# Prologue of a vision-tower layer on eight cores: the divisor's product moved ahead of the bias copies, power 0 taken as a constant, one table product moved ahead of the coefficients

## The chip, the cores and the metric

One Trainium2 chip, eight cores, no exchange between them: each core computes two of the sixteen channels. The metric is the device time of one execution in microseconds, taken on the slowest core. The median of three runs of the kernel before is 281.81 us (281.3 to 281.85).

## The reference, cut to what matters

```
dt = exp(log_dt);  w = -exp(log_w_real) + 1j * w_imag;  dtA = w * dt       # 256 rows x 64 states
Cm = (C[..., 0] + 1j * C[..., 1]) * (exp(dtA) - 1) / w
h  = 2 * real(einsum('chn,hnl->chl', Cm, exp(dtA * arange(512))))          # the state-space part
h  = layernorm(h + attention(h, ln_w, ln_b, W_in, W_out))                  # 16 heads of 32, rotary on half
h  = layernorm(h + ffn(h))                                                 # ternary weights, quantised rows
```

Only the first three lines are touched by the change, with the setup of the attention's bias beside them. A state number and its real or imaginary part make one partition (64 states x 2 = 128), a row of the 256 is a column.

## The kernel before, in words

**The powers.** exp(dtA * l) for l = 0..511 is not computed for each l. l is written as a sum of one member of each of four families of steps: v (0 to 7), u (8, 16, 24), y (32, 64, 96) and w (128, 256, 384). A table holds exp(dtA * s) for each step s: `va` the eight v powers, `fp` the nine others (later spread to `f_re` and `f_im` by DMA). Both are made in halves of 128 rows, so there are four pieces, n = 0 to 3: n even is a half of `va`, n odd a half of `fp`. A piece needs the angle of each power reduced to a turn (VectorE, `angles(n)`, L699 to L710, three instructions), its sine or cosine (ScalarE, `sines(n)`, L527 to L530), and the product with the decay (VectorE, `powers(n)`, L712 to L718). The decays are the exponentials of rho times the step, one ScalarE instruction per step for all 256 rows, 17 in all (L517 to L519). The first of them, and the first column of each half of `va`, belongs to power 0, which is 1 for the real part and 0 for the imaginary one.

**The coefficients.** (exp(dtA) - 1) / w is made by a chain on GpSimd: |w|^2 (L596 to L598), 2 - 2 tanh and its product with |w|^2 (L602, L603), whose reciprocal VectorE takes (L751), then L605 to L615, `chain(0)` for the first half of the rows (L619 to L632), its multiplication with C (`conjugates`, L389 to L409, ended by `s_c`), and `chain(1)` for the second half. VectorE's `coefficients(g)` (L720 to L727) then makes the w family of a quarter of the rows, for which it waits for `s_c` and for the spread tables. TensorE swaps real and imaginary parts of these (L478) and ScalarE takes them out of PSUM (L536).

**The state products.** Eight steps k of 32 rows. In each, VectorE multiplies the v powers with the u powers (L742 to L749), GpSimd multiplies the coefficients with the y powers (L640 and L642), ScalarE copies (L569, L570), and TensorE contracts them (L506) when all of these are there.

**Beside these**, the attention's weights are prepared. GpSimd copies the four layer-norm bias columns to 128 columns each (`bias_columns`, L229 to L232) after their DMA has landed; TensorE multiplies them with W_in (`bias_products`, L239), ScalarE copies the result out (L307) and squares the weights (L220), TensorE sums the norms in step 1 (L227) and VectorE goes on with them (L247).

**The order.** Each engine's order is the order in which the code is written; between engines there are semaphores. `s_pool` counts GpSimd's chain (`COEFFICIENTS` = 5 is reached behind L603, and L750 waits for it), `s_exp` the exponentials, `s_sin` the sines, `s_pow` the products, `s_load` three early loads: steps, the column constants `cols` and C. SyncE issues all loads at the start in this order: log_dt, parameters, matrices, steps, cols, C, layer-norm weight and bias, W_in in four parts, W_out; later it issues the spreading of `fp` to `f_re` and `f_im` when both pieces of a half are done (L446), and the loads of the ternary weights when the place of the attention weights is free (behind L290 and L297). In the attention stage, L154 begins the mean of one of the three ternary weights, behind the sums of their absolute values.

VectorE's order around the change (L750 to L760):

```
dve.reciprocal(rec, w2).then_inc(s_rec, 1)      # behind s_pool >= COEFFICIENTS
angles(0)
angles(1)
powers(0)
powers(1)
angles(2)
angles(3)
coefficients(0)
powers(2)
powers(3)
```

Of the kernel before, what the change touches and what calls it, by code (L numbers as in the profile page):

```python
# [14 lines left out]
ALU = mybir.AluOpType  # L15
ACT = mybir.ActivationFunctionType
# [3 lines left out]
P = 128  # L20
CHANNELS, S, D = 16, 256, 512
# [12 lines left out]
NV, NU = 8, LA // 8  # L34
# [5 lines left out]
def shape_constants():  # L40

    n = np.arange(P)
    ident = np.eye(P)
    swap = np.zeros((P, P))
    dup_re = np.zeros((P, P))
    dup_im = np.zeros((P, P))
    e, o = n[0::2], n[1::2]
    swap[o, e], swap[e, o] = -1, 1
    dup_re[e, e], dup_re[e, o] = 1, 1
    dup_im[o, e], dup_im[o, o] = 1, 1  # L50
    mats = np.stack([ident, swap, dup_re, dup_im, -swap], 1)
    steps = np.concatenate([np.arange(NV), NV * np.arange(1, NU), LA * np.arange(1, NY), LA * NY * np.arange(1, NW)])
    cols = np.zeros((P, 5))
    cols[0::2, 0] = 0.25
    cols[:, 1] = cols[:, 0] * TWO_PI * (1 - 2.0 ** -22)
    cols[0::2, 2], cols[1::2, 2] = 1.0, -1.0

    rot = DH // 2
    inv_freq = (1.0 / np.float32(10000.0) ** (np.arange(0, rot, 2, dtype=np.float32) / np.float32(rot))).astype(np.float32)
    ang = (np.arange(S, dtype=np.float32)[:, None] * inv_freq[None, :]).astype(np.float32)  # L60
    cos = np.cos(ang.astype(np.float64)).reshape(TT, P, rot // 2).transpose(1, 0, 2)
    sin = np.sin(ang.astype(np.float64)).reshape(TT, P, rot // 2).transpose(1, 0, 2)
    rope = np.stack([cos, -sin, sin], 1)
    one_hot = np.zeros((HEADS, HEADS, S))
    one_hot[np.arange(HEADS), np.arange(HEADS)] = 1.0
    return {
        "c_mats": mats.astype(np.float32),
        "c_steps": np.broadcast_to(steps, (P, len(steps))).astype(np.float32).copy(),
        "c_cols": cols.astype(np.float32),
        "c_rope": rope.astype(np.float32),  # L70
        "c_ident16": ident.astype(np.float16),
        "c_onehot": one_hot.astype(np.float16),
    }
# [241 lines left out]
def s4d_phase(nc, ps, X, mats, io, weights, attn, first_norm, spare, spare_too):  # L315
# [9 lines left out]
    NF = (NU - 1) + (NY - 1) + (NW - 1)  # L325
# [4 lines left out]
    with ExitStack() as ctx:  # L330
# [3 lines left out]
        def sem(name):  # L334
            return ctx.enter_context(nc.semaphore(name))


        va, rounds = sb("va", [P, S, NV]), sb("rounds", [P, S // 2, NV])
# [4 lines left out]
        s_par, s_load, s_dve, s_act, s_exp, s_sin = sem("s_par"), sem("s_load"), sem("s_dve"), sem("s_act"), sem("s_exp"), sem("s_sin")  # L343
        s_pow, s_dup, s_dup_out, s_coef, s_pool, s_rec = (sem(n) for n in ("s_pow", "s_dup", "s_dup_out", "s_coef", "s_pool", "s_rec"))
# [14 lines left out]
        fp, c1, c2, over_f, over_e = slices(spare, [S * NF, S * B, S * B, S * NF, S * NF])  # L359
        fp, ef = (x.rearrange("p (h l) -> p h l", l=NF) for x in (fp, over_e))  # L360
        c1, c2 = (x.rearrange("p (h c) -> p h c", c=B) for x in (c1, c2))
        l1, l2 = sb("l1", [P, HG, NW - 1, B]), sb("l2", [P, HG, NW - 1, B])
        ev = va
# [9 lines left out]
        phase_v = ps[:, 0:2, :].rearrange("p b (h l) -> p (b h) l", l=NV)  # L373
        phase_f = ps[:, 5:8, :].rearrange("p b f -> p (b f)")[:, 0:S // 2 * NF].rearrange("p (h l) -> p h l", l=NF)
# [6 lines left out]
        th, ang, rho, sin_, half, tanh_, turn, al, den, rec, w1, w2, w3, w4 = sm  # L381
# [38 lines left out]
        for k in range(STEPS):  # L420
            first = len(moves) if k else 0
# [13 lines left out]
        with nc.Block() as block:  # L435
# [75 lines left out]
            def _(act):  # L511
# [3 lines left out]
                act.activation(tanh_, rho, ACT.Tanh, scale=0.5).then_inc(s_act, 1)  # L515

                for n, count in enumerate(counts):  # L517
                    dst = ev[:, :, n] if n < NV else ef[:, :, n - NV]
                    act.activation(dst, rho, ACT.Exp, scale=float(count)).then_inc(s_exp, 1)  # L519
                act.wait_ge(s_dve, ANGLES)  # L520
                act.activation(sin_, ang, ACT.Sin).then_inc(s_act, 1)
                act.activation(half, ang, ACT.Sin, scale=0.5).then_inc(s_act, 1)
# [2 lines left out]
                act.wait_ge(s_load, 3 * 16)  # L525

                def sines(n):  # L527
                    ph = (phase_v, phase_f)[n % 2]
                    act.wait_ge(s_dve, ANGLES + TABLES * (n + 1))
                    act.activation(ph, ph, ACT.Sin, scale=-TWO_PI * (1 - 2.0 ** -22), bias=cols[:, 1:2]).then_inc(s_sin, 1)  # L530

# [28 lines left out]
                for k in range(STEPS):  # L560
                    h, b = slice(k * HC, k * HC + HC), k % 2
# [27 lines left out]
            def _(pool):  # L589
                ch = Chain(pool, s_pool)  # L590
                L = ch.link
                tt, ts = pool.tensor_tensor, pool.tensor_scalar
# [3 lines left out]
                L(tt(den, al, al, ALU.mult))  # L596
                L(tt(w1, wi, wi, ALU.mult))
                L(tt(den, den, w1, ALU.add))  # L598
                attn.bias_columns(pool)

                pool.wait_ge(s_act, 2)
                L(ts(w1, tanh_, -2.0, 2.0, ALU.mult, ALU.add))  # L602
                L(tt(w2, den, w1, ALU.mult))  # L603
                assert ch.n == COEFFICIENTS
                L(ts(w3, tanh_, 4.0, 0.0, ALU.mult, ALU.add))  # L605
                L(tt(w3, w3, den, ALU.mult))
                L(ts(w1, w1, 2.0, 0.0, ALU.mult, ALU.add))
# [52 lines left out]
            def _(dve):  # L660
                ch = Chain(dve, s_dve)
                L = ch.link
                tt, ts, stt = dve.tensor_tensor, dve.tensor_scalar, dve.scalar_tensor_tensor
# [35 lines left out]
                def angles(n):  # L699

                    h = slice(n // 2 * HALF, (n // 2 + 1) * HALF)
                    ph, k, first, width = ((phase_v, rounds[:], 0, NV), (phase_f, fp[:, h], NV, NF))[n % 2]
                    if n >= 2:

                        dve.wait_ge(s_pow, n - 1)
                    shape = [P, HALF, width]
                    L(tt(ph, turn[:, h].unsqueeze(2).to_broadcast(shape), steps[:, first:first + width].unsqueeze(1).to_broadcast(shape), ALU.mult))
                    L(ts(k, ph, cols[:, 0:1], MAGIC, ALU.add, ALU.add))
                    L(stt(out=ph, in0=k, scalar=-MAGIC, in1=ph, op0=ALU.add, op1=ALU.subtract))
                    assert ch.n == ANGLES + TABLES * (n + 1)  # L710

                def powers(n):  # L712

                    h = slice(n // 2 * HALF, (n // 2 + 1) * HALF)
                    table, ph, decay, exps = ((va, phase_v, ev, NV), (fp, phase_f, ef, NV + NF))[n % 2]
                    dve.wait_ge(s_exp, exps)
                    dve.wait_ge(s_sin, n + 1)
                    tt(table[:, h], ph, decay[:, h], ALU.mult).then_inc(s_pow, 1)  # L718

                def coefficients(g):  # L720

                    h = slice(g * HG, (g + 1) * HG)
                    dve.wait_ge(s_spread, 4 * 16 * (1 + ((g + 1) * HG > HALF)))
                    dve.wait_ge(s_c, 1 + ((g + 1) * HG > HALF))
                    L(tt(l1[:], ga[:, h, 0:B].unsqueeze(2).to_broadcast(wshape), f_re[:, h, W].unsqueeze(3).to_broadcast(wshape), ALU.mult))
                    L(tt(l2[:], c1[:, h].unsqueeze(2).to_broadcast(wshape), f_im[:, h, W].unsqueeze(3).to_broadcast(wshape), ALU.mult))
                    tt(ga[:, h, B:].rearrange("p h (w c) -> p h w c", c=B), l1[:], l2[:], ALU.add).then_inc(s_coef, 1)  # L727
# [27 lines left out]
                powers(1)  # L755
                angles(2)
                angles(3)
                coefficients(0)
                powers(2)
                powers(3)  # L760

                dve.wait_ge(s_pow, 4)
# [1384 lines left out]
```

## Time and profile before

| | |
|---|---|
| median of three runs | 281.81 us |
| the profiled execution | 281.57 us |
| its span, slowest core (core 4) | 279.8 us |
| spans of the eight cores | 275.1 to 279.8 us |
| VectorE busy | 221.0 us, 79% of the span |
| GpSimd busy | 181.4 us, 65% |
| ScalarE busy | 183.9 us, 66% |
| TensorE matmuls busy | 190.5 us, 68% |
| loads of the attention's W_in | 4 of 768 KB, 10.4 us from issue to landing |

The span runs from the first to the last instruction of a core; the profiled execution's time is 1.8 us longer than the span of its slowest core. PE is TensorE, DVE VectorE, ACT ScalarE, POOL GpSimd. A line L154 is line 154 of the kernel. Several engines are busy for two thirds to four fifths of the span, so no share alone tells what the first 45 us are bound by; their order in time does.

### The profile page before, as it was taken

What the parts mean: (1) busy time and instruction counts of PE and PEld (TensorE: products, weight loads), DVE (VectorE), ACT (ScalarE), POOL (GpSimd) and SP (SyncE); (2) the same over time, 40 slices, a digit from 0 to 9 for tenths busy, and PEclk for the clock granted to TensorE, in tenths of its full rate; (3) what the DMA queues carried; (4) which work ended last, traced back from release to release, by engine and by line L of the source; (5) the groups of instructions that cost most, each with busy time, mean ns of one, the idle gap of its engine ahead of it and who ended that gap; (6) DMA issues with size and microseconds to landing.
All of it is one profiled execution on the core that took longest, in us unless ns stands there. A gap on an engine that the chain in (4) does not pass through costs nothing. (4 is left out here: it accounts for less than half of the span.)

```text
span 279.8 us, 5410 instructions; the slowest of 8 cores (275.1 to 279.8 us)
## 1 busy us (share of the span) xinstructions
PE 190.5 (68%) x2062; PEld 100.0 (36%) x2062; DVE 221.0 (79%) x369; ACT 183.9 (66%) x252; POOL 181.4 (65%) x327
## 2 busy tenths in 40 slices
PE   0297248454533779667994997918948977979871
PEld 0142116323332334443541464504424423444430
DVE  3699998999697227977689697789487888798983
ACT  2977584060993493989596769557644599787730
POOL 2688997579754008977585897778772686763600
PEclk9999557975755579996898699975979979999998
DMA  6982140000066706390000764500000000001012
GB/s 148 295 317 101 69 165 12 2 2 2 20 217 210 190 0 205 96 282 20 0 0 2 276 186 165 202 0 2 0 2 1 0 1 2 0 0 40 1 39 75
DMA packets 7514, 23.42 MB, mean 84 GB/s; under 512 B 1584, under 2 KB 1584, under 8 KB 6320
## 3 DMA queue, kind: packets, MB, share of 16 engines
q1 hardware_dynamic: 7488, 23.08, 25.8%
q8 instruction: 16, 0.26, 0.4%
q14 instruction: 10, 0.08, 0.1%
HBM read 19.67 MB, written 1.05 MB: 74 GB/s over the span
## 5 line engine op out<-in xcount | busy, mean ns | idle before, releaser
L1900 PE MATMUL ps<-w,wi_hi 128*128 128x512 f16 x128 | 30.7, 395 | 2.8 <-DVE f_vb L2022 1.1
L164 ACT ACTIVATE slot<-slot,w_inv 128x2048 f32<-128x2048 f32 x12 | 23.4, 1994 | 9.3 <-DVE w_inv L160 9.3
L506 PE MATMUL ps<-w 128*32 128x32 f32 x512 | 13.4, 229 | 19.6 <-DVE w L749 10.8
L1843 POOL TENSOR_TENSOR f_u3b<-f_vb,wi_hi 128x512 f32<-128x512 f32 x15 | 19.2, 1289 | 9.7 <-ACT f_q3b L1920 5.2
L1020 PE MATMUL ps<-wi_lo,xT_hi 128*128 128x512 f16 x48 | 21.0, 437 | 0.0
L506 PEld LDWEIGHTS ps<-w 128*32 128x32 f32 x512 | 12.5, 141 | 23.8 <-issue 14.7
L1019 PE MATMUL ps<-wi_hi,xT_hi 128*128 128x512 f16 x48 | 20.9, 436 | 0.0
L1900 PEld LDWEIGHTS ps<-w,wi_hi 128*128 128x128 f16 x128 | 12.5, 101 | 19.4 <-ACT wi_hi L1575 2.7
L1351 DVE TENSOR_REDUCE mneg<-ps 128x4 f16<-128x1024 f32 x16 | 18.8, 1213 | 0.2 <-PE ps L1080 0.2
L1246 ACT ACTIVATE PT<-ps 128x1024 f32<-128x1024 f32 x16 | 15.5, 1021 | 5.1 <-PE ps L1144 5.1
L142 ACT ACTIVATE w<-slot 128x2048 f16<-128x2048 f32 x8 | 15.2, 1904 | 4.2 <-DMA slot<-L_ffn_w 4.2
L640 POOL TENSOR_TENSOR w<-ga,f_re 128x768 f32<-128x768 f32 x8 | 14.0, 1752 | 5.6 <-DVE ga L727 4.9
L1368 DVE RECIPROCAL cf<-ps 128x256 f32<-128x256 f32 x8 | 14.0, 1752 | 4.0 <-PE ps L1133 2.5
L239 PE MATMUL ps<-slot,lnb_b 128*128 128x512 f32 x24 | 13.5, 730 | 5.4 <-DMA slot<-L_attn_W_in 5.4
L1144 PE MATMUL ps<-QT,KT 112*128 112x256 f16 x64 | 11.5, 333 | 5.4 <-ACT PT L1246 3.7
L1358 DVE SCALAR_TENSOR_TENSOR qk<-ps,unq,qkv_bias 128x512 f32<-128x512 f32 x8 | 5.9, 750 | 11.6 <-PE ps L1022 11.5
L946 POOL TENSOR_TENSOR key_sums<-PT 128x512 f32<-128x512 f32 x8 | 11.6, 1476 | 4.2 <-ACT PT L1246 4.2
L1123 PE MATMUL ps<-PT,V 128*32 128x256 f32 x128 | 11.2, 478 | 4.6 <-DVE cf L1370 4.6
L478 PE MATMUL ps<-ga,mats 128*128 128x512 f32 x8 | 7.3, 1016 | 9.7 <-DVE ga L727 9.7
L1080 PE MATMUL ps<-KT,QT 96*128 96x256 f16 x64 | 10.0, 291 | 5.4 <-DVE mneg L1351 4.8
L1022 PE MATMUL ps<-wi_hi,xT_lo 128*128 128x512 f16 x48 | 13.6, 411 | 0.0
L1939 ACT ACTIVATE f_gate<-ps,f_d 128x512 f32<-128x512 f32 x16 | 10.8, 678 | 4.1 <-PE ps L1900 4.1
(301 smaller groups left out, 635.7 us busy)
## 6 DMA issues: line engine op xcount, KB each, us to landing
slot<-L_ffn_w SPq DMA_DIRECT2D x12, 1024.0 KB, 6.9
slot<-L_attn_W_in SPq DMA_DIRECT2D x4, 768.0 KB, 10.4
f_re<-w SPq DMA_DIRECT2D x4, 288.0 KB, 2.7
f_im<-w SPq DMA_DIRECT2D x4, 288.0 KB, 3.1
slot<-L_attn_W_out SPq DMA_DIRECT2D x1, 1024.0 KB, 14.6
wi_hi<-L_ffn_g SPq DMA_DIRECT2D x1, 1024.0 KB, 7.5
out<-X SPq DMA_DIRECT2D x4, 256.0 KB, 2.0
small<-s4d_c SPq DMA_DIRECT2D x1, 512.0 KB, 5.2
```

The costliest lines, as they stand in the source:

```text
L142: act.activation(self.out(w, i if w == 1 else 0), self.piece(i), ACT.Abs, accum_out=self.sums[:, self.QUARTERS * w + i:self.QUARTERS * w + ...
L164: act.activation(self.piece(i), self.piece(i), ACT.Tanh, scale=self.inv[:, w:w + 1]).then_inc(self.squashed, 1)
L506: ins = pe.matmul(ps[QUADRANT * e:QUADRANT * (e + 1), bank, col + lo:col + NY * NB], r1[:, b, hh].rearrange("p u v -> p (u v)"), src[:, hh ...
L640: tt(t1[:, b, :, 1:], ga[:, h, :].unsqueeze(2).to_broadcast(tshape), f_re[:, h, Y].unsqueeze(3).to_broadcast(tshape), ALU.mult).then_inc(s ...
L1019: pe.matmul(out, ah(k), bh(k), start=(k == 0), stop=False)
L1020: pe.matmul(out, ah(k), bl(k), start=False, stop=False)
L1022: ins = pe.matmul(out, al(k), bh(k), start=False, stop=(k == KD - 1))
L1246: act.activation(PT[:, y % 4].rearrange("p h k q -> p h (k q)"), ps[:, PAIRS[pr], :], ACT.Exp, scale=SCALE).then_inc(a_exp, 1)
L1351: dve.tensor_reduce(mneg[:, j % 2, 4 * (j // 2):4 * (j // 2) + 4], ps[:, PAIRS[j % 2], :].rearrange("p b (h k) -> p (b h) k", h=2), AX.X, ...
L1368: dve.reciprocal(cf[:, g % 2, :], ps[:, bank, S:2 * S]).then_inc(a_inv, 1)
L1843: pool.tensor_tensor(u3[:, cols], v[:, cols], g3[:, cols], ALU.mult).then_inc(K["f_u3"], 1)
L1900: ins = pe.matmul(ps[:, 2 * i + j % 2, :], qT[:, t, i, k, :], wT[:, k, 512 * j:512 * j + 512], start=(k == 0), stop=(k == KD - 1))
```

## The change

Three edits in the state-space prologue. GpSimd's L602 and L603 come before `bias_columns` and no longer behind it. The exponential of step 0 is left out; in its place, behind the exponential of step 7, ScalarE writes column 0 of `va` for all 256 rows from a constant column (1 on even partitions, 0 on odd ones), after a wait for the three early loads, and the semaphore counts stay as they were. VectorE's angles and products and ScalarE's sines of a `va` piece then take seven columns of each row and not eight. Last, VectorE's `powers(2)` comes before `coefficients(0)` and not behind it.

```diff
+    cols[0::2, 3] = 1.0
...
                 for n, count in enumerate(counts):
-                    dst = ev[:, :, n] if n < NV else ef[:, :, n - NV]
-                    act.activation(dst, rho, ACT.Exp, scale=float(count)).then_inc(s_exp, 1)
+                    if count:
+                        dst = ev[:, :, n] if n < NV else ef[:, :, n - NV]
+                        act.activation(dst, rho, ACT.Exp, scale=float(count)).then_inc(s_exp, 1)
+                    if n == NV - 1:
+
+                        act.wait_ge(s_load, 3 * 16)
+                        act.copy(va[:, :, 0], cols[:, 3:4].to_broadcast([P, S])).then_inc(s_exp, 1)
...
-                    ph = (phase_v, phase_f)[n % 2]
+                    ph = (phase_v[:, :, 1:], phase_f)[n % 2]
...
                 L(tt(den, den, w1, ALU.add))
-                attn.bias_columns(pool)
-
                 pool.wait_ge(s_act, 2)
                 L(ts(w1, tanh_, -2.0, 2.0, ALU.mult, ALU.add))
                 L(tt(w2, den, w1, ALU.mult))
                 assert ch.n == COEFFICIENTS
+                attn.bias_columns(pool)
...
-                    ph, k, first, width = ((phase_v, rounds[:], 0, NV), (phase_f, fp[:, h], NV, NF))[n % 2]
+                    ph, k, first, width = ((phase_v[:, :, 1:], rounds[:, :, 1:], 1, NV - 1), (phase_f, fp[:, h], NV, NF))[n % 2]
...
-                    table, ph, decay, exps = ((va, phase_v, ev, NV), (fp, phase_f, ef, NV + NF))[n % 2]
+                    table, ph, decay, exps = ((va[:, h, 1:], phase_v[:, :, 1:], ev[:, h, 1:], NV), (fp[:, h], phase_f, ef[:, h], NV + NF))[n % 2]
...
-                    tt(table[:, h], ph, decay[:, h], ALU.mult).then_inc(s_pow, 1)
+                    tt(table, ph, decay, ALU.mult).then_inc(s_pow, 1)
...
+                powers(2)
                 coefficients(0)
-                powers(2)
                 powers(3)
```

## Rows read from the trace of the kernel before

**Rows 1.** VectorE's timeline, core 4: start us, duration us, engine, line, operation [idle before].

```profile
10.46 0.29 DVE L695 TENSOR_SCALAR small<-small 128x256 f32<-128x256 f32 x1
...
12.46 1.75 DVE L751 RECIPROCAL small<-small 128x256 f32<-128x256 f32 x1 [1.71 <-POOL small L603]
14.13 1.21 DVE L707 TENSOR_TENSOR ps<-small 128x1024 f32<-128x1024 f32 x1
...
33.34 0.56 DVE L725 TENSOR_TENSOR l<-ga,f_re 128x384 f32<-128x384 f32 x1
...
34.66 0.69 DVE L727 TENSOR_TENSOR ga<-l 128x384 f32<-128x384 f32 x1
35.28 1.21 DVE L718 TENSOR_TENSOR va<-ps,va 128x1024 f32<-128x1024 f32 x1
...
37.79 0.96 DVE L742 TENSOR_TENSOR w<-ps,f_re 128x768 f32<-128x768 f32 x1
...
44.54 0.16 DVE L247 TENSOR_REDUCE norm<-ps 128x1 f32<-128x4 f32 x1 [1.06 <-PE ps L227]
```

**Rows 2.** GpSimd timeline, core 4.

```profile
9.86 1.29 POOL L232 COPY lnb_b<-attn_ln 128x128 f32<-128x128 f32 x4 [2.36 <-DMA attn_ln<-L_attn_ln_b]
11.12 0.40 POOL L602 TENSOR_SCALAR small<-small 128x256 f32<-128x256 f32 x1
11.60 0.73 POOL L603 TENSOR_TENSOR small<-small 128x256 f32<-128x256 f32 x1
...
14.37 1.55 POOL L610 TENSOR_TENSOR small<-small 128x256 f32<-128x256 f32 x1 [0.23 <-DVE small L751]
...
31.80 0.73 POOL L409 TENSOR_TENSOR w<-w 128x256 f32<-128x256 f32 x1
...
39.40 1.55 POOL L642 TENSOR_TENSOR first_of_third<-gb,f_im 128x768 f32<-128x768 f32 x1
```

**Rows 3.** ScalarE timeline, core 4.

```profile
7.96 3.90 ACT L519 ACTIVATE va<-small 128x256 f32<-128x256 f32 x8
...
16.04 1.28 ACT L521 ACT_TABLE_LOAD   x1
...
18.09 0.42 ACT L524 ACTIVATE small<-small 128x256 f32<-128x256 f32 x1
...
37.52 0.59 ACT L536 COPY gb<-ps 128x512 f32<-128x512 f32 x1 [0.80 <-PE ps L478]
```

**Rows 4.** TensorE timeline, core 4.

```profile
12.47 13.50 PE L239 MATMUL ps<-slot,lnb_b 128*128 128x512 f32 x24 [5.38 <-DMA slot<-L_attn_W_in]
...
41.21 0.33 PE L506 MATMUL ps<-w 128*32 128x32 f32 x8 [3.73 <-POOL first_of_third L642]
```

**Rows 5.** Busy time by stretch, core 4: stretch, length, then each engine, clock, DMA share, GB/s.

```profile
47.00:70.00 23.00, 10.98 (x396) 6.92 (x395) 21.90 (x32) 7.45 (x14) 17.15 (x10) 0.77 0.01 2
```

**Rows 6.** Timeline of all engines around 64 us, core 4.

```profile
64.35 3.40 POOL L297 TENSOR_TENSOR wi_lo<-slot,wi_hi 128x1536 f16<-128x1536 f32 x1
64.83 3.33 DVE L727 TENSOR_TENSOR ga<-l 128x384 f32<-128x384 f32 x1
```

**Rows 7.** Span and mean granted clock by core.

```profile
core 3: 275.1 us, clock 0.847
core 4: 279.8 us, clock 0.840
```

**Rows 8.** TensorE timeline in the attention stage, core 4.

```profile
127.82 2.17 PE L1080 MATMUL ps<-KT,QT 96*128 96x256 f16 x8 [1.72 <-DVE mneg L1351]
...
134.84 1.03 PE L1080 MATMUL ps<-KT,QT 96*128 96x256 f16 x8
```

**Rows 9.** VectorE timeline, core 3, L247 and the first two L154.

```profile
44.53 0.16 DVE L247 TENSOR_REDUCE norm<-ps 128x1 f32<-128x4 f32 x1 [1.06 <-PE ps L227]
...
98.22 0.15 DVE L154 TENSOR_REDUCE w_total<-ps 128x1 f32<-128x4 f32 x1
...
130.36 0.15 DVE L154 TENSOR_REDUCE w_total<-ps 128x1 f32<-128x4 f32 x1
```

**Rows 10.** VectorE timeline, core 4, the first two L154.

```profile
100.04 0.16 DVE L154 TENSOR_REDUCE w_total<-ps 128x1 f32<-128x4 f32 x1 [1.46 <-PE ps L149]
...
135.57 0.15 DVE L154 TENSOR_REDUCE w_total<-ps 128x1 f32<-128x4 f32 x1
```

## The prediction

> **What bounds the kernel now.** The change lies in the first 40 us, and the chain of waits that ended last was followed back only over the closing stage. So I read the timelines of the four engines on the slowest core, core 4, one after the other, each for what it waited for.
>
> VectorE has two holes. Its angle chain ends at 10.75 us; then it idles 1.71 us until L751, the reciprocal, which waited for GpSimd's L603 [rows 1]. The second hole is 1.06 us before L247, for which TensorE was late [rows 1]. Between them stand four half tables, each with three instructions for the angles and one for the product, of 1024 or 1152 columns, and the first coefficients (L725 to L727) at 33.34 us.
>
> GpSimd shows why L603 is late. It was free at 7.50 us (9.86 less 2.36 of idling) until L232, the copies of the layer-norm bias, whose DMA was the last thing to come [rows 2]. Only behind those copies stand L602 and L603, though their own input, the tanh, comes ahead of the exponentials, which start at 7.96 us [rows 3]: it was there by about 8.1 us. From L610 on GpSimd works without a real gap until L409 ends at 32.53 us, runs the second half's chain, and ends its first pair of products (L640, L642) at 40.95 us [rows 2]. TensorE's first block of state products, L506, starts at 41.21 us after 3.73 us of idling for exactly that L642 [rows 4]. L247 stands behind TensorE's next moves and norms. So up to 44.5 us the path is GpSimd's, from L610 through L642, then TensorE, then VectorE; VectorE's own work is ready before it. From L247 on VectorE carries the time: from 47 to 70 us it is busy for 21.90 of 23 us [rows 5].
>
> **Part 1: the divisor ahead of the bias columns.** L602 (0.40 us) and L603 (0.73 us) [rows 2] now need only the tanh: 8.1 + 0.40 + 0.08 issue + 0.73 gives 9.3 us. The bias DMA landed at 9.86 us, so L232 starts where it did and ends at 11.15 us; if the pair is slowed by 0.5 us it still ends near the landing. Who waits for the bias copies is TensorE's L239, which starts at 12.47 us for its own weights [rows 4]; that cover is 12.47 - 11.15 = 1.3 us wide, and beyond it each microsecond would move ScalarE's bias copies. The reciprocal then follows the angle chain: it starts near 10.80 us, 1.66 us earlier.
>
> One cost is not in the trace: L602 and L603 now run beside VectorE's angle chain. Below it is nothing. Above it is the sum of both, 1.13 us, if VectorE stood still for all of it. A nearer row: one L727 of 384 columns, for which L725 of the same size takes 0.56 us [rows 1], took 3.33 us where GpSimd's 3.40 us L297 had begun 0.48 us before it [rows 6], so a VectorE instruction can stand for the rest of a GpSimd one. VectorE's chain has gaps and some of its instructions read less, so I take 0.5 us: reciprocal at 11.3 us, 1.2 us earlier. The Trainium skill, page "SBUF — State Buffer", section "Who interferes with whom", says that a VectorE instruction with two SBUF inputs and a GpSimd instruction that reads SBUF exclude each other, whichever begins first keeping the port to its end. By that rule, which speaks against this edit, the VectorE term is the upper end; the trace agrees in L727.
>
> GpSimd's own gain: with the bias copies done at 11.15 us, L605 to L607, of the kinds of L602 and L603 (0.40, 0.73 and 0.40 us and three issue gaps), end near 12.9 us instead of a little ahead of L610's 14.37, and the reciprocal, at 11.3 + 1.75, is done at 13.0 us. L610 can start about 13.05 us instead of 14.37, 1.3 us earlier. L610 took 1.55 us against 0.73 us for the like L603 because L707 was running beside it [rows 1, 2]; there are four such multiplications by 256-column operands in SBUF (two tables, two halves), each lengthening one GpSimd instruction by about 0.8 to 1.0 us. They are still four, only struck at other places. If the first strikes L607 or L610, the rest is alike: the gain of GpSimd at L409 lies between 1.0 us (every strike at its fullest, one a little worse than now) and 1.6 us (the first table's strikes are shorter by 0.12 us each and one falls well). I take **1.3 us**, L409 ending at 31.2 us. ScalarE's squared half-sine is done at 18.51 us [rows 3]; GpSimd asks for it, behind the same six instructions as now, near 19.1 us, so it does not gate, with 0.6 us to spare.
>
> **Part 2: power 0 as a constant.** VectorE's first-table instructions shrink from 1024 to 896 columns, four per half. From 768 columns in 0.96 us (L742) and 1024 in 1.21 us (L707) [rows 1] a column costs about 1 ns, 0.125 us per instruction, 0.5 us per half, 1.0 us in all on VectorE. The row of seven in eight could be slower than a flat one; bounds are 0 and 1.0 us, and I take 1.0, since VectorE's rate in these rows is set by columns. ScalarE's sine loses 0.1 us twice, beside other work. ScalarE trades an exponential (0.49 us each, eight in 3.90) [rows 3] for a copy of the same 256 columns, which waits for three early loads; it comes at about 11.5 us, and VectorE, which waits for the same loads, shows no wait for them at 14.13 us. Cost nothing. If the copy needed a table of its own, two loads of 1.28 us [rows 3] would come; copies such as L536 follow the sines without one [rows 3], so I leave that at nothing.
>
> The first table's sines stand behind the squared half-sine on ScalarE and stay at 18.5 us; the second table's follow VectorE and move with it.
>
> **Part 3: the third table's product ahead of the coefficients.** VectorE reaches this place at 33.34 - 1.2 - 1.0 = 31.1 us. Its sines are ready: ScalarE needs to wait for the bias products only until about 26 us (L239 starts at 12.47 and runs 13.50) [rows 4], so it is done before 29 us. The product (like L707, 1.2 us less an eighth) covers 31.1 to 32.2 us, which hides GpSimd's end of L409 at 31.2. The coefficients then end near 34.2 us instead of 35.35 [rows 1]. TensorE's swap and the evacuation L536 followed after 2.17 us, ending 38.11 [rows 3]; now that is 36.9 us. GpSimd's L642 of the first step wants it at 39.40 - 1.3 = 38.1 us [rows 2]. Covered by 1.2 us; without this cover each microsecond of late coefficients would be one of L642. Order alone is thus worth nothing, and removes a VectorE wait of 0.1 us that would have been hidden.
>
> **The sum.** VectorE gains 1.2 + 1.0 = 2.2 us up to its first state step, at 37.79 us now [rows 1]. GpSimd gains 1.3 us and is what ends last at TensorE's L506. So the idle time before L247 grows from 1.06 to about 2 us, and L247 moves from 44.54 to 43.2 us. All that comes later follows VectorE from there. The profiled execution took 281.57 us with a span of 279.8, and the median of the runs shown is 281.81. Against its own time: 281.57 - 1.3 = 280.27; carried to the median, 281.81 - 1.3 = **280.5 us**. A change of 0.2%, 0.56 us, is about what a measurement can tell from none.
>
> **The rivals.**
> *VectorE carries all of its gain.* If GpSimd's strikes fall well (L613 or the copies between two of them), the gain is 2.2 us, 279.6; with half of core 4's later lag of 1.8 us shed besides, 278.7. For it: cores 3 and 4 were alike at 44.5 us and yet stood 1.8 us apart at the first L154, 5.2 us at the second, and 4.7 us at the end [rows 1, 7, 9, 10]: the lag is not of this stretch and may fall otherwise. Against: L506 waited for L642 and nothing else.
>
> *Absorbed.* GpSimd's gain shrinks below 0.56 us, as L602 and L603 are held up and each strike costs 1.0 us instead of 0.9, or the transfers of the later weights, which all eight cores wait for at L154, come at their own time. Then 281.5 us. Against: the kernel issues those transfers behind VectorE's L290, which moves along. For: the first L154 of core 4 is 1.8 us behind core 3's with the same start [rows 9, 10].
>
> *Slower, by the granted clock.* TensorE's scores (L1080) took 2.17 us for eight behind 1.72 us of idling, and 1.03 us for eight 7 us later [rows 8]: the lower level of 1.2 GHz and the upper one of 2.4. How often a block of the attention falls behind such a pause depends on how the engines meet. Between the two L154 core 4 took 35.5 us and core 3 32.1 us for the same work [rows 9, 10]. If the slowest core of the changed kernel loses half of that 3.4 us anew, it is 281.81 - 1.3 + 1.7 = 282.2 us, with the whole 283.9, in the middle 283.0. It decides from 1.3 us on. Against: core 4's course is already in the time now, so a further loss needs more pauses than the slowest core has, and the mean clocks of cores 3 and 4 are close, 0.847 and 0.840 [rows 7].
>
> The Trainium skill's rule above, taken to its worst (1.13 us for VectorE), leaves VectorE a gain of 1.5 us and GpSimd 1.0 us, which is 280.8 us and inside the forecast.
>
> **How the numbers follow.** The forecast, a gain of 0.6 to 2.0 us, has 0.52; its own range is 279.8 to 281.2. VectorE's whole gain or better, 0.16. Absorbed, 0.19. Slower, 0.13. So faster by over 0.2% is 0.52 + 0.16 = 0.68, within it 0.19, slower 0.13. The range runs from the full gain with the lag shed, 278.7, to the lower half of the slower case, 282.4; outside lies about 0.07 above and as much below and between estimates.
>
> **What would show it.** Right: L603 ends by 10.2 us, before the angle chain; L751 has nearly no idle time before it and starts at 10.8 to 11.7; L707 of the first table has 128x896 and near 1.09 us; L409 ends at 30.9 to 31.5; the first L642 ends near 39.7 and L506 still names it; L247 starts near 43.2 with about 2 us of idle time; L725 follows an L718 without waiting. Wrong: a table load beside the copy; the product of seven columns in eight at 1.2 us or more; L239 waiting for L232; L642 named as waiting for L536; or L247 earlier by 1.3 us while the first or second L154 on the slowest core is not, which would put the result in the transfers or the clock.

## The result, and the profile after

Over 22 runs of each the median fell from 281.83 to 280.83 us. The ratio, formed over the executions in which neither half of the cores ran longer at a lower granted clock, is 0.9962, 95% interval 0.9945 to 0.998: 1.07 us faster, 0.6 to 1.5 us. Forecast was 1.3 us. The profiled execution of the changed kernel took 279.76 us; its slowest core is core 3. The change adds lines, so that L751 of before is L756 now, L603 is L607, L610 is L615, L409 is L410, L707 is L712, L642 is L647, L506 is L507 and L247 is L248.

Spans of the changed kernel:

```profile
core 3: 277.9 us, clock 0.847
core 4: 277.0 us, clock 0.839
```

Cores 3 and 4 have changed places at the end (compare [rows 7]); which core is slowest is not decided in the stretch that was changed. To compare kernels there, I count from the start of the first decay product (L682 before, L687 now), which moves by some tenths with the arrival of the first loads. On core 4 before it started at 7.18 us, on core 3 after at 7.40.

VectorE's timeline of the changed kernel, core 3:

```profile
7.40 0.42 DVE L687 SCALAR_TENSOR_TENSOR small<-small,ps 128x256 f32<-128x256 f32 x1 [1.79 <-PE ps L463]
...
9.05 0.92 DVE L696 SCALAR_TENSOR_TENSOR small<-small 128x256 f32<-128x256 f32 x1
...
11.60 1.75 DVE L756 RECIPROCAL small<-small 128x256 f32<-128x256 f32 x1
13.27 1.07 DVE L712 TENSOR_TENSOR ps<-small 128x896 f32<-128x896 f32 x1
...
16.70 1.87 DVE L712 TENSOR_TENSOR ps<-small 128x1152 f32<-128x1152 f32 x1
...
22.75 1.36 DVE L723 TENSOR_TENSOR w<-ps,w 128x1152 f32<-128x1152 f32 x1 [0.21 <-ACT ps L536]
...
32.23 1.09 DVE L723 TENSOR_TENSOR va<-ps,va 128x896 f32<-128x896 f32 x1
33.24 0.60 DVE L730 TENSOR_TENSOR l<-ga,f_re 128x384 f32<-128x384 f32 x1
...
43.39 0.16 DVE L248 TENSOR_REDUCE norm<-ps 128x1 f32<-128x4 f32 x1 [1.11 <-PE ps L228]
```

The second L707 of the kernel before, core 4:

```profile
17.95 1.59 DVE L707 TENSOR_TENSOR ps<-small 128x1152 f32<-128x1152 f32 x1
```

The idle time ahead of the reciprocal is gone and L712 has 896 columns in 1.07 us, as told. But L696 took 0.92 us (its like, L691, took 0.43 before), the second L712 took 1.87 us (1.59 before), and the second product, L723 of 1152 columns, found its sines 0.21 us late. The idle time ahead of L248 is 1.11 us; it has not grown to 2.

GpSimd's timeline of the changed kernel, core 3, against [rows 2]:

```profile
8.45 0.42 POOL L606 TENSOR_SCALAR small<-small 128x256 f32<-128x256 f32 x1 [0.88 <-ACT small L516]
8.95 0.73 POOL L607 TENSOR_TENSOR small<-small 128x256 f32<-128x256 f32 x1
9.88 1.50 POOL L233 COPY lnb_b<-attn_ln 128x128 f32<-128x128 f32 x4 [0.20 <-DMA attn_ln<-L_attn_ln_b]
...
13.51 1.41 POOL L615 TENSOR_TENSOR small<-small 128x256 f32<-128x256 f32 x1 [0.32 <-DVE small L756]
...
16.61 0.72 POOL L618 TENSOR_TENSOR small<-small 128x256 f32<-128x256 f32 x1
17.43 1.39 POOL L619 TENSOR_SCALAR small<-small 128x256 f32<-128x256 f32 x1
...
24.22 1.12 POOL L399 TENSOR_SCALAR small<-small 128x128 f32<-128x128 f32 x1
...
28.20 1.66 POOL L408 TENSOR_TENSOR w<-small 128x256 f32<-128x256 f32 x1
...
30.69 0.72 POOL L410 TENSOR_TENSOR w<-w 128x256 f32<-128x256 f32 x1
...
38.25 1.55 POOL L647 TENSOR_TENSOR first_of_third<-gb,f_im 128x768 f32<-128x768 f32 x1
```

L607 ends at 9.68 us, the bias copies follow their DMA at 9.88, L615 starts at 13.51 (14.37 before). Four instructions are still lengthened beside an L712: L615 (1.41 for 0.73), L619 (1.39 for 0.41), L399 (1.12 for 0.37), L408 (1.66 for 0.67). L410 ends at 31.41, L647 at 39.80.

ScalarE's and TensorE's timelines of the changed kernel, core 3, against [rows 3, 4]:

```profile
11.41 0.67 ACT L525 COPY va<-small 128x256 f32<-128x256 f32 x1
...
37.45 0.59 ACT L542 COPY gb<-ps 128x512 f32<-128x512 f32 x1 [1.42 <-PE ps L479]
```

```profile
12.91 13.21 PE L240 MATMUL ps<-slot,lnb_b 128*128 128x512 f32 x24 [5.61 <-DMA slot<-L_attn_W_in]
...
40.06 0.33 PE L507 MATMUL ps<-w 128*32 128x32 f32 x8 [2.64 <-POOL first_of_third L647]
```

The constant column costs ScalarE 0.47 us to the next start and brings no table load. L240 still waits for its own weights. L507 still waits for GpSimd's L647. But the swapped pair left ScalarE at 38.04 us (L542), only 0.21 us before L647 took it up.

The same for all cores and all kernels of this study. Medians over the eight cores, in us from the start of the first decay product: `rec` start of the reciprocal, `conj` end of GpSimd's last conjugate product of the first half, `step` VectorE's first state step, `pair` end of the swapped pair on ScalarE, `gps` end of GpSimd's first pair of state products (L642), `norm` start of the norms' reduction (L247).

```
            rec   conj   step   pair    gps   norm
before     5.16  25.23  30.48  30.81  33.63  37.24
changed    4.17  23.99  29.15  30.60  32.39  35.98
p1         4.17  24.29  29.52  29.84  32.71  36.30
p2         5.08  24.88  30.02  30.47  33.30  36.89
p3         5.27  25.33  30.59  32.04  33.81  37.37
p12        4.17  23.99  29.11  29.56  32.41  36.00
ddve       4.17  24.00  30.14  30.62  32.40  36.50
dpool      4.17  24.80  29.11  30.57  33.42  37.01
dcoef      4.17  24.05  30.25  31.70  33.33  36.92
early      2.60  23.95  29.07  29.53  32.37  35.96
lnfirst    4.73  24.80  30.05  30.37  33.21  36.76
ahead      3.30  23.79  31.42  31.88  33.50  37.75
turnps     4.01  21.76  28.02  29.47  31.09  34.69
turnps12   4.01  21.75  27.94  28.39  30.17  34.25
```

In the changed kernel `norm` is 1.26 us earlier, `gps` 1.24 and `step` 1.33. The sizes alone do not tell which of the two `norm` follows; the cores and the experiments do. On six of the eight cores of the changed kernel `norm` lies between 35.95 and 36.08, while the time has an interval of several tenths of a per cent. So the mechanism is read from the marks, and the time only confirms where it can.

The two others, cores 1 and 6, reach `norm` at 36.64 and 36.70, although their `step` is early (28.78 and 28.81): `norm` followed GpSimd there and not VectorE. GpSimd's timeline of the changed kernel, core 1, shows why:

```profile
10.82 1.20 POOL L233 COPY lnb_b<-attn_ln 128x128 f32<-128x128 f32 x4 [1.04 <-DMA attn_ln<-L_attn_ln_b]
...
13.41 1.25 POOL L612 TENSOR_SCALAR small<-small 128x256 f32<-128x256 f32 x1
...
17.16 1.73 POOL L618 TENSOR_TENSOR small<-small 128x256 f32<-128x256 f32 x1
```

There the DMA of the layer-norm bias came at 10.82 us instead of 9.88. The copies ended later, and L612, which is through before VectorE's first L712 on the other cores, fell beside it and took 1.25 us for 0.41 (beside the second L712 it was L618 there, 1.73 us for 0.72, and L619 went free). The wait that the change took out of the divisor's way thus still stands in GpSimd's chain, behind the divisor, with 0.3 us of slack (the idle time ahead of L615 on core 3).

### The profile page after: what moved, and what is told of

Same layout as the page of the kernel before. It is cut to its first block and busy times, and to the rows that moved or that the text cites. A ratio compares the mean times of both kernels' runs of the same rounds, so it can differ in the third digit from the quotient of the medians.

```text
span 277.9 us, 5411 instructions; the slowest of 8 cores (273.7 to 277.9 us)
## 1 busy us (share of the span) xinstructions
PE 187.8 (68%) x2062; PEld 99.1 (36%) x2062; DVE 222.0 (80%) x369; ACT 184.0 (66%) x252; POOL 182.0 (65%) x327
## 5 line engine op out<-in xcount | busy, mean ns | idle before, releaser
L507 PE MATMUL ps<-w 128*32 128x32 f32 x512 | 13.8, 231 | 20.4 <-DVE w L754 12.2
L507 PEld LDWEIGHTS ps<-w 128*32 128x32 f32 x512 | 12.7, 142 | 24.4 <-issue 15.3
L1024 PE MATMUL ps<-wi_hi,xT_hi 128*128 128x512 f16 x48 | 20.2, 420 | 0.0
L1025 PE MATMUL ps<-wi_lo,xT_hi 128*128 128x512 f16 x48 | 20.0, 417 | 0.0
L240 PE MATMUL ps<-slot,lnb_b 128*128 128x512 f32 x24 | 13.2, 718 | 5.6 <-DMA slot<-L_attn_W_in 5.6
L645 POOL TENSOR_TENSOR w<-ga,f_re 128x768 f32<-128x768 f32 x8 | 12.4, 1552 | 5.4 <-DVE ga L732 4.9
L479 PE MATMUL ps<-ga,mats 128*128 128x512 f32 x8 | 7.3, 1017 | 10.2 <-DVE ga L732 10.2
```

Source lines behind the costliest of these rows:

```text
L240: ins = pe.matmul(self.ps[:, 2 + n, :], self.lnb_b[:, k, :], self.wi[:, k, n * D:(n + 1) * D], start=(k == 0), stop=(k == KD - 1))
L507: ins = pe.matmul(ps[QUADRANT * e:QUADRANT * (e + 1), bank, col + lo:col + NY * NB], r1[:, b, hh].rearrange("p u v -> p (u v)"), src[:, hh ...
L1024: pe.matmul(out, ah(k), bh(k), start=(k == 0), stop=False)
L1025: pe.matmul(out, ah(k), bl(k), start=False, stop=False)
```

## The experiments

The marks are those of the table. A ratio is the time over that of the kernel before, taken beside it, with its 95% interval. Two theories stood against each other. G: GpSimd's chain, from the product with the reciprocal to L642, is what ends last, and its gain is the kernel's gain. V: VectorE's own gain is.

**The three parts, each alone, and the first two together.** p1 is the kernel before with

```diff
-                attn.bias_columns(pool)
-
                 pool.wait_ge(s_act, 2)
                 L(ts(w1, tanh_, -2.0, 2.0, ALU.mult, ALU.add))
                 L(tt(w2, den, w1, ALU.mult))
                 assert ch.n == COEFFICIENTS
+                attn.bias_columns(pool)
```

> Part 1 alone: the two products of the divisor ahead of the bias copies, nothing else changed. Theory G (the path is GpSimd's chain from L610 to its first pair of products): this part carries the whole gain. From the first decay product (L682) to the norms' reduction (L247) 1.2 to 1.4 us less than the kernel before, time 280.6 to 281.0 where the kernel before has 281.8. Rival V (VectorE's own work carries the gain): only the reciprocal's 0.9 us of lead arrives, and the constant column's share is missing, so about 0.8 of 1.35 us.

Measured: `norm` 0.94 us earlier, ratio 0.9961 (0.993 to 0.9993). GpSimd's `conj` moved by 0.94 us as well. This part carries three quarters of the gain, not all of it. That is nearer to V's 0.8 us than to G's 1.2 to 1.4, so this run does not decide between the two.

p2 is the changed kernel with that edit and the order of the coefficients undone, so that the constant column alone is left.

> Part 2 alone: power 0 as a constant column, nothing else changed. Theory G: VectorE reaches its first state step 0.7 to 1.0 us earlier, but GpSimd's chain starts with the reciprocal where it did, so the norms' reduction moves by 0 to 0.2 us and the time by less than 0.2 us. Rival V: the norms' reduction 0.7 to 1.0 us earlier and the time 0.3% shorter.

Measured: `norm` 0.35 us earlier, ratio 0.9995 (0.997 to 1.002). More than G's 0 to 0.2 us and less than V's 0.7: `conj` itself came 0.35 us earlier, though the reciprocal started only 0.08 us earlier. The angle product of 896 columns holds GpSimd back about 0.12 us less, twice (1.42 for 1.55 us and 1.12 for 1.22 us on core 3 of p2 and core 4 of before). `norm` moved with `gps` (0.33 us) and less than `step` (0.46 us), as if the column paid through GpSimd.

p3 is the kernel before with

```diff
                 angles(3)
+                powers(2)
                 coefficients(0)
-                powers(2)
                 powers(3)
```

> Part 3 alone: the third table's product ahead of the first coefficients. In the kernel before GpSimd's last conjugate product ends at 32.53 us, 0.8 us before VectorE wants it, so nothing waits less; the coefficients end 1.1 us later and with them the swapped pair that GpSimd's L642 needs. That pair was ready at 38.1 us and wanted at 39.4. Theory G: 0 at the norms' reduction with the pair at 39.2, barely in time; time within 0.2 us. Rival C (the coefficients' way over TensorE and ScalarE is already limiting): 0.3 to 1.0 us later.

Measured: `pair` 1.23 us later, `gps` 0.18 and `norm` 0.13 us later, ratio 0.9992 (0.9964 to 1.0021). Some 0.1 us of that stood in the reciprocal and in `conj` already, ahead of the edit. The pair was barely covered, as G says.

p12 is the changed kernel with that order back.

> The changed kernel without part 3, coefficients back ahead of the third table's product. Theory G: norms' reduction as in the changed kernel within 0.1 us, since GpSimd's products stay last; the swapped pair leaves ScalarE about 1.0 us earlier than the changed kernel's, 37.0 and not 38.0 us. Time that of the changed kernel within 0.3 us. Rival C: 0.3 us or more faster than the changed kernel.

Measured: `norm` 36.00 against 35.98, `pair` 29.56 against 30.60, ratio 0.9947 (0.9921 to 0.9972), which overlaps with the changed kernel's. By the marks parts 1 and 2 are the whole gain; part 3 gives nothing, and eats 1.0 us of the pair's cover.

**Which engine's work ends last.** Three kernels add work to the changed one. ddve:

```diff
                 coefficients(0)
+                L(dve.reciprocal(rounds[:, :, 1:2], rounds[:, :, 1:2]))
                 powers(3)
```

> The changed kernel with one more VectorE instruction, a reciprocal of 128 columns of a table that is no longer needed (about 0.95 us), between the first coefficients and the fourth table's product; nothing reads its result. Theory G: VectorE's first state step comes 0.95 us later, the idle time ahead of the norms' reduction shrinks from 1.1 to about 0.2 us, and the reduction does not move. Rival V: it moves by 0.9 us and the time with it.

Measured: `step` 0.99 us later, `norm` 0.52 us later; ratio 0.9969 (0.9919 to 1.0018). G foretold 0 and V 0.9, and neither came. The row for L507 in ddve's TensorE timeline, core 4, tells why:

```profile
40.71 0.33 PE L507 MATMUL ps<-w 128*32 128x32 f32 x8 [3.16 <-DVE w L754]
```

TensorE's first block now waits for VectorE's L754, the third instruction of the first state step; so it does on six of the eight cores. The idle time of 1.1 us ahead of L248 is not VectorE's slack; the slack is the distance between the end of L754 (39.48 us in the changed kernel, core 3) and the start of L507 (40.06), about half a microsecond. Of 0.99 us added, it hid 0.47.

dpool does one GpSimd product twice (and raises the count that the chain is to reach by one):

```diff
                 L(tt(al_n, al, w1, ALU.mult))
+                L(tt(al_n, al, w1, ALU.mult))
```

> The changed kernel with L618, a GpSimd product of 256 columns (0.73 us, with its gap 0.81), done twice in a row. Theory G: GpSimd's last conjugate product, its first pair of state products and the norms' reduction all come 0.8 us later (0.5 to 1.1, as the chain then meets VectorE's two-input multiplications at other places); the idle time ahead of the reduction grows from 1.1 to 1.9 us. Rival V: the reduction stays.

Measured: `conj` 0.81, `gps` 1.03, `norm` 1.03 us later, ratio 1.0019 (0.9965 to 1.0073). On core 3 the idle time ahead of the reduction grew:

```profile
44.28 0.16 DVE L248 TENSOR_REDUCE norm<-ps 128x1 f32<-128x4 f32 x1 [2.17 <-PE ps L228]
```

`step` did not move later (29.11). GpSimd's chain is what ends last, with VectorE half a microsecond behind it; V falls.

dcoef puts ddve's instruction between `powers(2)` and `coefficients(0)`.

> The changed kernel with the same 0.95 us VectorE instruction, placed ahead of the first coefficients. The swapped pair left ScalarE at 38.04 us and GpSimd took it up at 38.25, so by the theory the cover is 0.2 us: the pair comes 0.95 us later, GpSimd waits 0.7 us for it, and the norms' reduction moves by 0.7 us. Had the cover been the 1.2 us of the prediction, the reduction would not move.

Measured: `pair` 1.10, `gps` 0.94, `norm` 0.94 us later, ratio 1.0068 (1.0021 to 1.0114). GpSimd in dcoef, core 3:

```profile
39.19 1.55 POOL L647 TENSOR_TENSOR first_of_third<-gb,f_im 128x768 f32<-128x768 f32 x1 [0.88 <-ACT gb L542]
```

The wait that the prediction looked for in the changed kernel, and held for 1.2 us away, is there after 0.2 us. The time does not fit the mark: `norm` is 0.32 us earlier than in the kernel before, yet the ratio lies above 1. What came in between lies behind 45 us and stays open; only the mark is read here.

**An earlier start of the chain.** early is p12 with the reciprocal moved behind L696 and the bias copies moved behind L612 (the lines that go away at the old places are left out here):

```diff
                 L(stt(out=ang, in0=turn, scalar=-p1, in1=th, op0=ALU.mult, op1=ALU.add))
+                dve.wait_ge(s_pool, COEFFICIENTS)
+                dve.reciprocal(rec, w2).then_inc(s_rec, 1)
...
                 L(ts(w1, w1, 2.0, 0.0, ALU.mult, ALU.add))
+                attn.bias_columns(pool)
```

> The changed kernel without part 3, with VectorE's reciprocal moved into the angle chain, behind its first three-term reduction (L696), and GpSimd's bias copies moved behind L612. The chain's results are wanted by ScalarE only at 16 us, so its delay costs nothing. Theory G: the reciprocal is done 1.5 us earlier, GpSimd's first product with it starts at about 13.1 us and not 13.5, ahead of VectorE's first multiplication and not blocked by it; last conjugate product 0.4 to 1.1 us earlier, norms' reduction as much, time 279.6 to 280.4. Rival V: VectorE's total is the same, so nothing moves.

Measured: the reciprocal 1.57 us earlier, `norm` 0.02 us; ratio 0.9961 (0.9925 to 0.9996). GpSimd in early, core 3:

```profile
11.59 1.69 POOL L233 COPY lnb_b<-attn_ln 128x128 f32<-128x128 f32 x4
13.26 1.60 POOL L615 TENSOR_TENSOR small<-small 128x256 f32<-128x256 f32 x1
```

L615 no longer waited for anything, but VectorE's first L712 had begun 0.09 us before it, and it took 1.60 us where it takes 0.73 alone. The reciprocal's 1.57 us were never to be had: in the changed kernel GpSimd had waited only 0.32 us for it (L615's idle time). L615 started 0.25 us earlier and took 0.19 us longer than the 1.41 us of the changed kernel. The expectation of 0.4 to 1.1 us was wrong.

lnfirst is the kernel before with the two small loads of the layer norm issued ahead of C's 512 KB (and no longer behind it; that part is left out here):

```diff
                 sp.dma_start(cols, io["c_cols"]).then_inc(s_load, 16)
+                for i, name in enumerate(("L0_attn_ln_w", "L0_attn_ln_b")):
+                    sp.dma_start(attn.ln[:, i, :], io[name]).then_inc(attn.ln_loaded, 16)
                 sp.dma_start(craw, io["s4d_c"]).then_inc(s_load, 16)
```

> The kernel before with one difference: the two small loads of the layer-norm weight and bias are issued ahead of the load of C and not behind it. If L602 and L603 were late because the bias copies waited for their transfer, the copies start at about 7.6 us in the 0.9 us in which GpSimd has no work, the divisor's product ends near 10.1 us and the reciprocal follows VectorE's angle chain as in the changed kernel. Theory G: norms' reduction 0.9 to 1.2 us earlier than in the kernel before, like part 1 alone, and time 0.3% to 0.4% shorter. Rival: the small transfers come late wherever they are issued, or C now comes too late for VectorE; then nothing is gained.

Measured: reciprocal 0.43, `norm` 0.48 us earlier, ratio 0.9953 (0.9921 to 0.9984). Half of the expected at the marks, though the copies did start early: at 7.2 to 7.7 us on six cores, at 8.15 and 8.32 on cores 2 and 3. GpSimd and VectorE in lnfirst, core 1:

```profile
9.18 0.77 POOL L603 TENSOR_TENSOR small<-small 128x256 f32<-128x256 f32 x1
...
10.58 0.78 POOL L606 TENSOR_TENSOR small<-small 128x256 f32<-128x256 f32 x1
```

```profile
9.40 0.83 DVE L692 SCALAR_TENSOR_TENSOR small<-small 128x256 f32<-128x256 f32 x1
...
10.80 0.70 DVE L694 TENSOR_SCALAR small<-small 128x256 f32<-128x256 f32 x1
...
12.03 1.75 DVE L751 RECIPROCAL small<-small 128x256 f32<-128x256 f32 x1
```

The divisor's product (L603) ended at 9.95 us and the reciprocal waited for nothing. What held it was VectorE's own angle chain, which now ran beside GpSimd's products and took 4.73 us from the decay product, for 3.57 on core 4 of the kernel before.

ahead is the changed kernel with lnfirst's order of the loads, the bias copies back ahead of the divisor's products, early's reciprocal inside the angle chain, the constant column behind the squared half-sine, and part 3 undone.

> The changed kernel with the loads of the layer norm ahead of C, the bias copies back ahead of the divisor's products, the reciprocal inside the angle chain, the constant column written behind the squared half-sine, and coefficients ahead of the third table's product. Theory G: GpSimd's first product with the reciprocal starts near 12.0 us and not 13.5; ScalarE's squared half-sine, then done at 18.3 us, becomes its gate, so the last conjugate product comes 0.5 to 1.1 us earlier than in the changed kernel. From 0.5 us on VectorE's own first state step is what TensorE waits for, so the norms' reduction comes 0.4 to 0.7 us earlier, and the time is about 0.5 us under the changed kernel's. Rival: the blocking between the two engines takes it back; no difference.

Measured: `norm` 1.77 us later than in the changed kernel, 0.51 later than before; ratio 0.9963 (0.9932 to 0.9993). A miss at the mark. One cause is a row of its VectorE timeline, core 3:

```profile
11.49 1.75 DVE L695 RECIPROCAL small<-small 128x256 f32<-128x256 f32 x1 [2.60 <-POOL small L605]
```

The bias copies waited for their DMA until 9.21 us, so the divisor came late, and the reciprocal, now in the middle of VectorE's chain, held everything behind it for 2.60 us. In early the same reciprocal followed without a gap, as the products stood ahead of the copies. The other cause shows on core 2, where the reciprocal followed without a gap too (2.59 us behind the decay product) and `step` was still at 30.17, for 29.07 in early:

```profile
13.62 0.70 DVE L698 TENSOR_SCALAR small<-small 128x256 f32<-128x256 f32 x1
14.36 0.77 DVE L699 TENSOR_SCALAR small<-small 128x256 f32<-128x256 f32 x1
```

Behind the reciprocal VectorE's chain ran beside GpSimd's products and L697 to L699 took 0.84, 0.70 and 0.77 us, for 0.42, 0.29 and 0.29 in early. The time did not follow the mark here, and these runs don't show why. The part behind 45 us is uneven: `norm` of the changed kernel, p12 and early agrees within 0.04 us, and yet the first L154 of core 4, where they agree as well, starts at 99.85, 100.61 and 97.34 us.

**What lengthens the instructions.** turnps is the changed kernel with one line:

```diff
         th, ang, rho, sin_, half, tanh_, turn, al, den, rec, w1, w2, w3, w4 = sm
+        turn = ps[:, 7, 512 - S:512]
```

> The changed kernel with one difference: the tile of turns (256 columns) lies in PSUM and not in SBUF, so that L712 and L696 to L698 have only one input in SBUF. The four lengthenings of GpSimd's chain beside L712 (1.41 for 0.73, 1.39 for 0.41, 1.12 for 0.37, 1.66 for 0.73 us) cost 3.3 us, and GpSimd's part in flight costs VectorE 0.5 us at each of two L712 and 0.5 us at L696. If the two exclude each other on SBUF inputs, all this goes: GpSimd waits for ScalarE's squared half-sine (18.7 us) instead, its last conjugate product comes 2.0 to 2.7 us earlier, and VectorE's first state step 1.0 to 1.6 us. Then the order of part 3 is what limits: the swapped pair leaves ScalarE near 36.7 us and GpSimd waits for it, so L507 and the norms' reduction gain about 0.5 to 0.9 us. If the lengthening had another cause, nothing moves.

Measured, against the changed kernel: `conj` 2.23 us earlier, `step` 1.13, `norm` 1.29 us, more than the 0.5 to 0.9 expected; ratio to the kernel before 0.9947 (0.9898 to 0.9995). turnps12 has the coefficients ahead of the third table's product besides.

> The same with part 3 undone: coefficients ahead of the third table's product. The coefficients and the swapped pair come 1.0 us earlier, GpSimd does not wait for them, and VectorE's own first state step is what TensorE waits for last. Norms' reduction 1.2 to 1.6 us earlier than in the changed kernel, 0.5 to 0.9 us earlier than with part 3 kept; time 279.2 to 279.8 us where the changed kernel has 280.8. If the order of part 3 were worth nothing here too, both would be alike.

Measured: `pair` 1.08 us and `norm` 0.44 us earlier than in turnps, `norm` 1.73 us earlier than in the changed kernel and 2.99 than before; ratio 0.9905 (0.9858 to 0.9953). The order was worth a little less than the 0.5 us expected, the whole a little more than the 1.6. Its VectorE timeline, core 3:

```profile
8.97 0.42 DVE L697 SCALAR_TENSOR_TENSOR small<-ps,small 128x256 f32<-128x256 f32 x1
...
16.23 1.37 DVE L713 TENSOR_TENSOR ps<-ps,small 128x1152 f32<-128x1152 f32 x1
```

its GpSimd timeline:

```profile
13.04 0.73 POOL L616 TENSOR_TENSOR small<-small 128x256 f32<-128x256 f32 x1 [0.37 <-DVE small L757]
...
16.27 0.41 POOL L620 TENSOR_SCALAR small<-small 128x256 f32<-128x256 f32 x1
...
18.60 0.45 POOL L629 TENSOR_TENSOR small<-small 128x128 f32<-128x128 f32 x1 [1.43 <-issue]
...
23.43 0.37 POOL L400 TENSOR_SCALAR small<-small 128x128 f32<-128x128 f32 x1
...
26.66 0.67 POOL L409 TENSOR_TENSOR w<-small 128x256 f32<-128x256 f32 x1
```

and TensorE's first block:

```profile
38.05 0.33 PE L508 MATMUL ps<-w 128*32 128x32 f32 x8 [3.16 <-DVE w L755]
```

With one input of L713 (L712 of the changed kernel) in PSUM, L616 takes 0.73 us, L620 and L400 0.41 and 0.37, L409 0.67; and the other way round, L697 takes 0.42 us and the second L713 1.37. GpSimd even idles 1.43 us ahead of L629. The row names no releaser; the code waits there for the squared half-sine, which left ScalarE at 18.47 us, 0.13 us before. So these lengthenings, on both engines, hang on both inputs of the VectorE instruction lying in SBUF. Where they still do, the lengthening stays: beside the coefficients (L731 to L733) three GpSimd products of 128 columns take 0.65 us for 0.45. But two inputs are not the whole story, as L694 of lnfirst and L698 and L699 of ahead are lengthened with a single SBUF input.

In turnps GpSimd's L648 waited 0.89 us for the swapped pair (core 3): there the order of part 3 costs 0.44 us at `norm`. In turnps12 that is gone, and the block waits for VectorE's L755. By the marks this is the fastest version of the study. By the time it is clearly faster than the kernel before; its interval just overlaps with that of the changed kernel, and widely with that of turnps.

## Why the prediction was right, and where its steps were off

The direction, the place and nearly the size were right: 1.3 us forecast at L247, 1.26 measured there, 1.07 us (0.6 to 1.5) in the time. Step by step:

*What bounds the kernel* held: dpool moved the reduction with GpSimd's work, and L507 names L647. *Part 1, the divisor*: L607 ended at 9.68 us inside the predicted 10.2, and the reciprocal came 0.99 us earlier for 1.2 (0.5 us of what is missing to the ideal 1.66 is L696, at 0.92 us for 0.43). The clash with the angle chain was taken at 0.5 us, and was 0.6 (from the decay product to its end the chain took 4.2 us, for 3.6 before). p1 gives this part 0.94 us of the path. *GpSimd's gain* of 1.3 us at L409: 1.24 by the medians. The DMA of the bias was taken as landing where it did on core 4; its spread over the cores (start of the copies up to 10.46 us on core 2 before, 10.82 on core 1 after) was not in the sum, and it costs cores 1 and 6 some 0.7 us.

*Part 2* was right on VectorE only by the shortened instructions: 0.39 us less from the first L712 to the second, 0.13 us in the product, and as much in the other half. It was taken at 1.0 us net, and 0.34 us arrived: VectorE reached the first state step 1.33 us earlier in all, not 2.2. What failed is a term left at nothing, VectorE's own standing still beside GpSimd: the two L712 of 1152 columns grew from 1.59 and 1.61 to 1.87 and 1.88 us, since they began 0.09 and 0.07 us after a GpSimd product and no longer 0.35 and 0.34 us after it, and had to stand for the rest of it. Another 0.13 us went into the wait for ScalarE's sine ahead of the second product. That GpSimd gains from a shorter VectorE instruction stood in the bounds only; p2 measured 0.35 us.

*Part 3* was costed at nothing, and p12 shows nothing. But its cover was mis-sized: 1.2 us predicted, 0.2 us measured, because the coefficients followed VectorE's smaller gain, and came at 33.24 us instead of 32.2 (0.2 us of this is the later start of this execution). That the edit cost nothing was luck, by 0.2 us: by dcoef, with the coefficients 0.2 us later still this edit would have begun to cost.

*The sum's side remark* that the idle time before L247 would grow to 2 us was wrong: it stayed at 1.1 us, since VectorE gained no more than GpSimd. The prediction also read all of that idle time as VectorE's slack; the slack is 0.5 us (ddve).

*The rivals.* VectorE carrying all of its gain fell with dpool, ddve and cores 1 and 6 of the changed kernel. Absorbed fell with the time's interval, whose lower end is just its bound of 0.56 us. No further loss by the clock shows on the two cores that the prediction looked at: their mean clocks are 0.847 and 0.839 on cores 3 and 4, and the time gained what L247 gained within its interval. What part of the 1.07 us comes from later stages can't be told from these runs.

The Trainium skill's rule, page "SBUF — State Buffer", section "Who interferes with whom", that two SBUF inputs on VectorE and a reading GpSimd instruction exclude each other, whichever comes first keeping the port, is borne out by turnps12 in both directions, with 1.41 against 0.73 us on GpSimd and 0.92 against 0.42 us on VectorE (L696 beside L607). The upper end that the prediction took, 1.13 us on VectorE, was not reached; it was 0.6.

## What to carry to other kernels

When two engines' chains run side by side, price an edit on the one whose end is waited for, and look for the slack at that wait (here TensorE's L507) and not at the engine's next idle time, which may have another cause. Where the same instruction has several durations in a timeline, such as 0.73 and 1.41 us, the difference is a term of its own: removing its cause with one line was worth as much at `norm` (1.29 us) as the whole reordering (1.26 us), and 1.73 us with part 3 undone besides. When a wait is taken away, the most that can be won by it on the waiting engine is the idle time that stood there: early brought the reciprocal 1.57 us forward for an idle time of 0.32 us. A cover that is worked out from a gain of another part is as uncertain as that gain.

## What the runs showed of the hardware that had not been expected

The lengthening works in both directions, and goes to whichever instruction begins second. An L712 of 1152 columns takes 1.37 us undisturbed and 1.87 us when it begins 0.09 us behind a GpSimd product of 0.73 us. One of 896 columns that begins 0.09 us ahead of a GpSimd product lengthens that product from 0.73 to 1.60 us (early). Moving one small operand (256 columns) to PSUM removed both at no cost to the readers: the product of 896 columns takes 1.07 us from either place. Only the one-input instructions that write the turns slowed, from 0.29 to 0.43 us each.

A VectorE instruction with one input can be held as well: TENSOR_SCALAR of 256 columns from SBUF to SBUF takes 0.29 us (L695 before), and 0.70 to 0.77 us beside GpSimd's products (L694 of lnfirst, L698 and L699 of ahead).
